# Cross-attention and mixture-of-experts layer: the first layer norm and the gate rows' norm by columns with scalar operands, the centring on ScalarE, and new ticks for attention

### What is the reference?

```python
def layernorm(x): return (x - mean(x)) / sqrt(var(x) + 1e-5)

# first half: cross-attention
t = layernorm(x)                                    # (8, 512, 256)
k, v = split(ctx @ W_src.T + b_src) * mask;  q = (t @ W_tgt.T + b_tgt) * mask
attn = softmax(where(mask == 0, -inf, q @ k.T / sqrt(32)))
x = x + concat([t, attn @ v]) @ W_out.T + b_out
# second half: experts
f = layernorm(x)
scores = sigmoid(l2norm(f) @ l2norm(gate_w).T)      # 16 gates
combine = top-8 scores, divided by their sum, scattered over the 16 experts
y_e = (silu(f @ w_gate[e]) * (f @ w_up[e])) @ w_down[e]
out = x + sum_e combine_e * y_e + shared expert(f)
```

### Which lines change?

The inverse square root of the first norm and of the gate rows works on one column (128x1 or 16x1) at a time, and each Newton step becomes two `tensor_scalar` instructions whose other operands are per-partition scalars; before it was three, with second tensors as operands. A first norm so has 8 + 8 + 32 + 4 = 52 small instructions before the centring, where it had 20. The four centrings of batches 1 to 7 move from VectorE to ScalarE (`x * rstd - mean * rstd`); batch 0 keeps them on VectorE. A semaphore `xn` takes the place of the end of `ln1`. The ticks of attention's steps are set anew (some of them are shown). The second layer norm is as before.

```diff
-N_LN1, N_LN2, N_GROWS, N_GATE = 24, 28, 18, 14
+def rsqrt_steps(columns):
+    return (2 + 3 * 2) * columns
+
+N_SMALL1 = 8 + 8 + rsqrt_steps(4) + 4
+N_LN1, N_LN2, N_GROWS, N_GATE = N_SMALL1 + 4, 28, 3 + rsqrt_steps(1) + 3, 14
...
-        at(t - 3.3, ("turn_x", b, 0))
-        at(t - 3.2, ("hi_x", b, 0))
-        at(t - 2.3, ("lo_x", b, 0))
-        at(t - 1.2, ("turn_x", b, 1))
+        at(t - 3.5, ("turn_x", b, 0))
+        at(t - 2.7, ("hi_x", b, 0))
+        at(t - 2.1, ("lo_x", b, 0))
+        at(t - 1, ("turn_x", b, 1))
...
-                at(t + (3.2, 3.8, 7.6, 11.3, 14.6, 15.7)[3 * a + i], ("e_add", g, a, i))
+                at(t + (2.7, 2.8, 5, 11.3, 14.6, 14.7)[3 * a + i], ("e_add", g, a, i))
...
-        at(t + 20.4, ("attend", g, 1))
+        at(t + 19.7, ("attend", g, 1))
...
             for i, s in enumerate(chain("ln1", N_LN1, c + 1)):
-                at(t + 0.2 + i, s)
+                at(t + 0.3 + 0.45 * i, s)
...
+                elif kind == "ln1" and step[1] > 0 and step[2] >= N_SMALL1:
+                    _, b, i = step
+                    q = i - N_SMALL1
+                    act.wait_ge(sem("ln1"), N_SMALL1 * (b + 1))
+                    act.wait_ge(sem("x_t"), 2 * b)
+                    copy(XN[:, q, :], X1[:, 4 * b + q, :], ACT.Identity, bias=NMR1[:, q:q + 1], scale=RS1[:, q:q + 1]).then_inc(
+                        sem("xn"), 1)
...
+        def rsqrt_columns(dve, done, at, tag, v, w, y, i):
+            c = v.shape[1]
+            a, b = small[tag, "a"], small[tag, "b"]
+            n, q = divmod(i, c)
+            col = slice(q, q + 1)
+            dve.wait_ge(done, at + i - c + 1)
+            if n == 0:
+                ins = dve.engine.tensor_scalar(a[:, col].bitcast(I32), v[:, col].bitcast(I32), 1, None, ALU.arith_shift_right)
+            elif n == 1:
+                ins = dve.engine.tensor_scalar(y[:, col].bitcast(I32), a[:, col].bitcast(I32), -1, RSQRT_SEED, ALU.mult, ALU.add)
+            elif n % 2 == 0:
+                ins = dve.engine.tensor_scalar(b[:, col], y[:, col], y[:, col], w[:, col], ALU.mult, ALU.mult)
+            else:
+                ins = dve.engine.tensor_scalar(y[:, col], b[:, col], 1.5, y[:, col], ALU.add, ALU.mult)
+            ins.then_inc(done, 1)
...
-                    elif i == 8:
-                        dve.wait_ge(done, at)
-                        engine.tensor_scalar(VE1[:, :], MV1[:, :, 1], LN_EPS, None, ALU.add).then_inc(done, 1)
-                    elif i < 20:
-                        rsqrt(dve, done, at, "1", VE1[:, :], RS1[:, :], i - 9)
-                    else:
-                        q = i - 20
-                        dve.wait_ge(done, LN1 * b + 20)
+                    elif i < 12:
+                        dve.wait_ge(done, at + i - 3)
+                        engine.tensor_scalar(VE1[:, i - 8:i - 7], MV1[:, i - 8, 1:2], LN_EPS, None, ALU.add).then_inc(done, 1)
+                    elif i < 16:
+                        engine.tensor_scalar(W1[:, i - 12:i - 11], MV1[:, i - 12, 1:2], LN_EPS, -0.5, ALU.add, ALU.mult).then_inc(
+                            done, 1)
+                    elif i < N_SMALL1 - 4:
                         if b > 0:
-                            dve.wait_ge(sem("x_t"), 2 * b)
+                            dve.wait_ge(sem("xn"), 4 * b)
+                        rsqrt_columns(dve, done, at + 16, "1", VE1, W1, RS1, i - 16)
+                    elif i < N_SMALL1:
+                        q = i - (N_SMALL1 - 4)
+                        dve.wait_ge(done, at + N_SMALL1 - 8 + q + 1)
+                        engine.tensor_scalar(NMR1[:, q:q + 1], MV1[:, q, 0:1], -1.0, RS1[:, q:q + 1], ALU.mult, ALU.mult).then_inc(
+                            done, 1)
+                    elif b == 0:
+                        q = i - N_SMALL1
+                        dve.wait_ge(done, N_SMALL1)
                         engine.tensor_scalar(XN[:, q, :], xs[:, q, :], MV1[:, q, 0:1], RS1[:, q:q + 1], ALU.subtract,
-                                             ALU.mult).then_inc(done, 1)
+                                             ALU.mult).then_inc(sem("xn"), 1)
...
-                        rsqrt(dve, done, i - 1, "g", GN[:, :], GR[:, :], i - 2)
+                        rsqrt_columns(dve, done, 2, "g", GN, GV, GR, i - 3)
```

More of the change, by code:

```diff
@@ L71, in project @@
         if half == 0:
-            at(t + 2.3, ("mask_bias", c))
-        at(t + (1.5 if half == 0 else 0), ("q", p))
+            at(t + 2.7, ("mask_bias", c))
+        at(t + (2.5 if half == 0 else 0.4), ("q", p))
         at(t + 2, ("out_q", p))
-        at(t + 4.8, ("k", p, 0))
-        at(t + 6.8, ("k", p, 1))
+        at(t + 4.6, ("k", p, 0))
+        at(t + 6.4, ("k", p, 1))
         at(t + 4.6, ("hi_q", p))
-        at(t + 5.6, ("hi_k", p))
+        at(t + 6.4, ("hi_k", p))
         at(t + 7.1, ("lo_k", p))
[L80 to L83, removed]
+        at(t + 8.6, ("stack", p, 0))
+        at(t + 13, ("stack", p, 1))
+        at(t + 14, ("bias_row", p))
+        at(t + 14.2, ("stack", p, 2), ("stack", p, 3))
         if half == 0:
-            at(t + 8, ("v", c, 0, 0))
-            at(t + 12.4, ("v", c, 0, 1))
-            at(t + 12.1, ("out_v", c, 0))
+            at(t + 8.4, ("v", c, 0, 0))
+            at(t + 12.2, ("v", c, 0, 1))
+            at(t + 11.9, ("out_v", c, 0))
             return
-        at(t + 7.6, ("y", c, 0, 0))
-        at(t + 8.5, ("out_y", c, 0, 0))
+        at(t + 7.8, ("y", c, 0, 0))
+        at(t + 8.1, ("out_y", c, 0, 0))
         at(t + 9.3, ("y", c, 0, 1))
-        at(t + 10.3, ("out_y", c, 0, 1))
+        at(t + 10.1, ("out_y", c, 0, 1))
         at(t + 12, ("v", c, 1, 0))
         at(t + 13.7, ("v", c, 1, 1))
-        at(t + 13.9, ("out_v", c, 1))
+        at(t + 13.5, ("out_v", c, 1))
     def next_x(b, t):
-        at(t - 3.3, ("turn_x", b, 0))
-        at(t - 3.2, ("hi_x", b, 0))
-        at(t - 2.3, ("lo_x", b, 0))
-        at(t - 1.2, ("turn_x", b, 1))
-        at(t - 2.1, ("hi_x", b, 1))
-        at(t - 0.4, ("lo_x", b, 1))
+        at(t - 3.5, ("turn_x", b, 0))
+        at(t - 2.7, ("hi_x", b, 0))
+        at(t - 2.1, ("lo_x", b, 0))
+        at(t - 1, ("turn_x", b, 1))
+        at(t - 0.9, ("hi_x", b, 1))
+        at(t - 0, ("lo_x", b, 1))
     first = [("first_loads",), ("ones",), *chain("ln1", 8, 0), ("wt_hi",), *[("ctx", 0, k) for k in range(4)],
@@ L111, in attention @@
              ("v", 0, 0, 0), ("q", 1), ("v", 0, 0, 1), ("out_q", 1), ("out_v", 0, 0), ("bias_row", 1)]
-    at(-38.7, *first)
+    at(-41.9, *first)
     for i, s in enumerate(chain("ln1", N_LN1, 1)):
-        at(-25.3 if i < 10 else -14.8 + 0.5 * (i - 10), s)
-    at(-12.8, ("v", 0, 1, 0))
+        at(-26.6 if i < 30 else -14.8 + 0.25 * (i - 30), s)
+    at(-14, ("v", 0, 1, 0))
     at(-12.7, ("v", 0, 1, 1))
-    at(-12.9, ("out_v", 0, 1))
+    at(-15.9, ("out_v", 0, 1))
     at(-12.5, ("bo",))
[L119 to L125, removed]
+    at(-7.5, ("x_bo", 0))
+    at(-7.4, ("load_x", 2), ("load_x", 3))
+    at(-10.7, ("y", 0, 0, 0))
+    at(-7.1, ("out_y", 0, 0, 0))
+    at(-9.3, ("y", 0, 0, 1))
+    at(-6.8, ("out_y", 0, 0, 1))
+    at(-6, ("k", 1, 0))
     at(-5.6, ("k", 1, 1))
-    at(-4.4, ("hi_q", 1), ("x_bo", 1))
-    at(-4.3, ("hi_k", 1))
-    at(-4.5, ("lo_k", 1))
+    at(-7.4, ("hi_q", 1), ("x_bo", 1))
+    at(-4.5, ("hi_k", 1))
+    at(-4.1, ("lo_k", 1))
     for h, t in enumerate((-2, -1, 0, 1)):
@@ L145, in attention @@
             for i in range(3):
-                at(t + (3.2, 3.8, 7.6, 11.3, 14.6, 15.7)[3 * a + i], ("e_add", g, a, i))
+                at(t + (2.7, 2.8, 5, 11.3, 14.6, 14.7)[3 * a + i], ("e_add", g, a, i))
         at(t + 10.6, ("attend", g, 0))
-        at(t + 20.4, ("attend", g, 1))
+        at(t + 19.7, ("attend", g, 1))
         at(t + 20.2, ("out_o", g))
-        at(t + 21.8, ("turn_s", g))
+        at(t + 22.2, ("turn_s", g))
         at(t + 21.6, ("recip", g))
-        at(t + 22.9, ("spread", g))
-        at(t + 25, ("turn_r", g))
-        at(t + 25.5, ("norm_u", g))
+        at(t + 23.1, ("spread", g))
+        at(t + 25.4, ("turn_r", g))
+        at(t + 25.3, ("norm_u", g))
         at(t + 27.2, ("hi_u", g))
@@ L158, in attention @@
             at(t + 31, ("y", g // 2, 1, 1), ("out_y", g // 2, 1, 0))
-            at(t + 31.7, ("out_y", g // 2, 1, 1))
+            at(t + 31.5, ("out_y", g // 2, 1, 1))
     for c in range(1, B):
@@ L169, in attention @@
             for i, s in enumerate(chain("ln1", N_LN1, c + 1)):
-                at(t + 0.2 + i, s)
-            at(t + 25, ("x_bo", c + 1))
+                at(t + 0.3 + 0.45 * i, s)
+            at(t + 24, ("x_bo", c + 1))
         if 4 <= c + 2 < B:
-            at(t + 3.9, ("load_x", c + 2))
+            at(t + 5.9, ("load_x", c + 2))
     for i, s in enumerate(chain("grows", N_GROWS)):
@@ L178, in attention @@
     t = 16 * (NG - 2)
-    at(t + 7.2, ("second_starts",))
+    at(t + 8.4, ("second_starts",))
     at(t + 9.6, ("early_w", 0))
@@ L185, in attention @@
     at(t, ("early_w", 2))
```

(52 more changed lines are left out.)

### What did one profiled run look like?

How to read it: one execution, slowest core, us unless ns; L and a number is a source line. 1 busy time by engine, 2 the same in 40 slices (tenths; PEclk the granted TensorE clock), 3 DMA queues, 4 the chain that set the end, 5 groups by cost and what they waited for, 6 DMA issues and landing times.

```text
span 1128.9 us, 14736 instructions
## 1 busy us (share of the span) xinstructions
PE 1048.3 (93%) x5238; PEld 792.2 (70%) x5238; DVE 732.3 (65%) x1401; ACT 439.0 (39%) x805; POOL 357.9 (32%) x199
## 2 busy tenths in 40 slices
PE   4879999799999998779899999999999999999997
PEld 3646666566666674438788888888888888888885
DVE  6867877987877757738746556556466565565543
ACT  3335465455455555424433232232233322323322
POOL 2458696768696976432410000000000000000000
PEclk9989999899999999879999999999999999999999
DMA  6442424242423224113412112122121121220320
GB/s 223 107 128 55 125 62 118 57 120 55 128 59 102 58 59 111 34 61 105 133 48 81 41 66 77 28 85 75 46 78 56 57 76 38 67 84 20 100 69 19
DMA packets 65609, 87.87 MB, mean 78 GB/s; under 512 B 10656, under 2 KB 31024, under 8 KB 65536
## 3 DMA queue, kind: packets, MB, share of 16 engines
q1 hardware_dynamic: 63936, 85.09, 26.1%
q10 hardware_dynamic: 1600, 1.84, 0.5%
HBM read 56.97 MB, written 4.46 MB: 54 GB/s over the span
## 4 chain that ended last, share of the span: by engine, by line
PE 75%; DVE 17%; ACT 2%; issue 2%; SPq 1%; DMA 1%; POOL 1%; DVEq 0%; ACTq 0%; POOLq 0%
PE ps L604 42%; PE pst L604 16%; PE ps L710 5%; DVE mx L1077 4%; PE ps L683 4%; PE pst L699 3%; PE ps L610 3%; DVE xn L1014 2%; DVE rs L985 1%; DVE rs_b L983 1%; PE ps L717 1%; DVE rs_a L981 1%; DVE ve L1006 1%; DVE k_l L1051 1%; SPq L555 1%
## 5 line engine op out<-in xcount | busy, mean ns | idle before, releaser
L604 PE MATMUL ps<-x_h,weights 128*128 128x512 f32 x1088 | 367.3, 399 | 0.8 <-DVE x L1070 0.8
L604 PEld LDWEIGHTS ps<-x_h,weights 128*128 128x128 f32 x1088 | 206.7, 190 | 50.9 <-DVE x L1070 1.0
L1077 DVE TENSOR_REDUCE mx<-ps 128x1 f32<-128x512 f32 x256 | 172.7, 681 | 87.0 <-PE ps L683 86.6
L604 PE MATMUL ps<-x_l,weights 128*128 128x512 f32 x544 | 215.9, 397 | 0.0
L803 ACT ACTIVATE hh<-qb 128x512 fp32r<-128x512 f32 x136 | 86.0, 632 | 302.5 <-DVE qb L1208 290.2
L604 PE MATMUL pst<-hh,weights 128*128 128x512 f32 x544 | 196.9, 403 | 0.0
L803 ACT ACTIVATE e_buf<-pst 128x512 f32<-128x512 f32 x256 | 147.9, 600 | 119.8 <-PE pst L699 117.0
L1203 DVE TENSOR_TENSOR qb<-ps,sg 128x512 f32<-128x512 f32 x136 | 94.0, 691 | 154.4 <-PE ps L604 150.0
L1262 POOL TENSOR_TENSOR e_sums<-e_sums,e_buf 128x1024 f32<-128x1024 f32 x64 | 153.7, 2401 | 11.2 <-ACT e_buf L803 4.4
L1210 DVE TENSOR_TENSOR hl<-qb,hh 128x512 fp32r<-128x512 f32 x136 | 94.2, 693 | 95.0 <-ACT hh L803 95.0
L683 PE MATMUL ps<-k_stack,q_stack 97*128 97x512 f32 x256 | 114.5, 449 | 25.8 <-DVE mx L1077 24.5
(11 more groups left out here) (140 smaller groups left out, 1410.0 us busy)
## 6 DMA issues: line engine op xcount, KB each, us to landing
cb<-combine_scratch SPq DMA_DIRECT2D x128, 256.0 KB, 3.2
q_stack<-q_h SPq DMA_DIRECT2D x128, 64.0 KB, 2.0
k_stack<-k_h SPq DMA_DIRECT2D x124, 64.0 KB, 2.0
ctx_raw<-in_ctxT SPq DMA_DIRECT2D x7, 1024.0 KB, 5.4
x<-in_x SPq DMA_DIRECT2D x8, 512.0 KB, 6.5
q_stack<-q_l SPq DMA_DIRECT2D x64, 64.0 KB, 2.0
out_x<-ob SPq DMA_DIRECT2D x16, 256.0 KB, 2.3
k_stack<-k_l SPq DMA_DIRECT2D x62, 64.0 KB, 2.0
```

What stands on the lines that cost most here:

```text
L604: ins = engine.matmul(dst, lhsT, rhs, start=start and n == 0, stop=stop and n == len(terms) - 1)
L1077: engine.tensor_reduce(MX[:, g % 2, h // 2, h % 2, q:q + 1], bank(step), AX.X, ALU.max).then_inc(sem("max"), 1)
```

### How long did it take before?

| | us |
|---|---|
| time, median of 3 runs (lowest to highest) | 1133.07 (1130.41 to 1133.38) |
| the profiled execution's own time | 1130.72 |
| its span | 1128.9 |

### What happened to the run time?

New time over old: 0.9702, so faster.

The changed kernel takes 1098.16 us (median of 4 runs, 1096.98 to 1100.27); the kernel before took 1132.33 us in the runs beside it. The ratio is 0.9702, with a 95% interval of 0.968 to 0.9724: 34 us less, more than twice the 14 us forecast. The profiled execution's span went from 1128.9 to 1095.2 us, 33.7 us less.

The account below looks back on a forecast made before the run. TensorE was taken to set attention's pace, waiting for VectorE's row maxima behind held norm instructions. Of 16 + 5 = 21 us, 15 were counted on, less 1: 1133 - 14 = 1119 us, range 1108 to 1131.

Parts of the forecast that it names:

- I read the long ones as held by GpSimd: VectorE's 128x4 products (mean 680 ns) and centrings (1090 ns) in attention were taken as held by GpSimd, busy 41 of 53.7 us.
- The gain of a period: In attention, TensorE's idle time in a batch's period was to fall from 3.4 towards 1 us, up to 2.4 us.
- Number of periods: The gain per period in attention was counted over seven periods, 16 us in all.
- At most 5.8 us a batch: On VectorE, the held 128x4 instructions become 44 single columns of 131 ns each, at most 5.8 us a batch.
- The period with the clock at 0.94 may give back some 5 us: One attention period at clock 0.94, with 39 matmuls fewer, might gain some 5 us more.
- Two thirds of these 21 us: Of the 21 us possible gain in attention, about two thirds, put at 15 us, was counted on.
- Less 1 us for a longer chain in front of the first projection: At the start, a longer chain before the first projection was to cost 1 us.
- The centrings in ScalarE's queue: These or the new ticks might delay exponentials and lower the clock in more periods; two could give 1140 us; slower: 0.08.
- The experts' part: The experts, outside attention, were to stay as they are.

### Why was the prediction right in kind and short in size?

**The main cause.** TensorE's pace in attention was set by VectorE's row maxima, which stood behind norm instructions in VectorE's queue, and those were held by GpSimd's 2.4 us additions until an addition ended, so that a product on 128x4 took about 2.0 us in place of 0.15. The change replaces nearly all of them by instructions that are not held. Shown by cutting the additions to 2 of 512 columns: so cut, the kernel before takes 1081.4 us and the changed one 1082.2 us, while with the full additions they are 34 us apart (1132.3 and 1098.2 us). This reading was in the prediction ("I read the long ones as held by GpSimd"), and it held.

The forecast was 14 us, added up from 16 for TensorE's idle time in attention, 5 for a stretch at a lower clock, 6 off as a discount and 1 off for a longer start. What the profiled executions show for these terms is 22.8, 6.7, nothing off, and 4.3 gained; the rest of the span lost 0.1 us. The terms are taken one by one. (A period is the time of one batch in attention, from VectorE's multiplication by the reciprocal softmax sums, `norm_u`, to the one two groups later.) The sum is also loose in its rounding: 7 times 2.4 is 16.8, and two thirds of 21 are 14 and not 15; that moves the forecast by less than 2 us.

**The gain of a period: 2.4 us was forecast, 4.55 us was measured.** This is the step that failed first of all. I took the idle share of TensorE in a stretch of 60 us around the last batch, 1.06 us, as the measure of what can be won: 3.4 us of idle time down to 1 us. The stretch still held the end of the last norm; the period without a norm idles for 0.50 us, and the changed kernel's for 0.47. And idle time is not all that a wait costs: for the same 305 matmuls TensorE's busy time fell from 50.34 us in 53.70 to 48.68 us in 49.15. So 1.7 us of the 4.55 us were hidden in "busy", and 2.9 us in idle time. My reading is that a matmul behind a wait has nothing ahead of it to overlap with, so that its exposed part counts as busy: the period before has 7 waits of TensorE, the one after 2, and in the full period a matmul takes 160 ns on average, where one behind a wait for a maximum is recorded with 487 ns in the mean. No run tests that reading by itself. The right measure was in the trace before: a period with a norm took 53.70 us, the one without 48.36 us for 300 matmuls, which is about 49.2 us for 305 (an estimate). That comparison would have given about 4.5 us.

**Number of periods: seven were counted, five were there.** Of the seven periods after the first `norm_u`, five carry a first norm: 5 times 4.55 us is 22.8 us, where 7 times 2.4 us gave 16. The other norms come before the first `norm_u`. That the count was too high hid part of the error in the gain of a period; this was luck.

**"At most 5.8 us a batch" for the single columns.** They took 7.3 us of VectorE in a period. The price of 131 ns was read from an instruction whose scalars are constants; with one per-partition scalar a column took 205 ns, with two 266. The 128x4 form had taken 8.9 us, so this part of VectorE's work shrank by only 1.6 us. What changed is the longest of these instructions, behind which a maximum can stand: 0.27 us in place of 2.0. That fits what the parts are worth: putting the 128x4 form back cost 21 us, putting the centrings back, 4.9 us of work a period before, only 8 us.

**"The period with the clock at 0.94 may give back some 5 us".** The size was near, but the cause behind it was not named. Periods 2 and 3 gained 6.7 us beyond the 4.55 us of the others, and what lies in them is the gate rows' norm: with the new ticks alone in the kernel before they still took 57.35 and 59.18 us where the others took 53.3, and with the first norm's 128x4 form put back in the changed kernel, the gate rows staying by columns, 53.0 and 53.76 us where the others took 52.8. In the kernel before, the 16x1 instructions were held up to 2.0 us (at 206.35, 212.98, 215.33 and 217.88 us) about where TensorE waited and its granted clock was 0.83 in slices of 10 us (200 to 210 and 220 to 230 us), at the lower of its two levels for a part of each; after, the clock is 1.00 in both periods. How much of the 6.7 us is the wait and how much the lower clock was not separated. The clock can be at most some 3.5 us of it: it was 0.97 over the 57.34 and the 58.54 us, and the missing 0.03 of them is 3.5 us (an estimate).

**"Two thirds of these 21 us".** The discount took 6 us off and had no row behind it. It was to cover what the new instructions and ScalarE's centrings might cost; they cost nothing that shows in a period: 49.15 us with the change, and 49.3 us in the kernel before with the additions cut.

**"Less 1 us for a longer chain in front of the first projection".** The chain is longer, and by more: TensorE's wait for the first centrings grew from 12.3 to 16.7 us, 4.4 us. Where the additions were cut, and hardly a hold was left to take away, the first `norm_u` came 3.1 us later with the change. With the full additions it came 4.3 us earlier (94.11 us against 98.44), since the norms of batches 1 and 2, which come before it, were held as well: with the 128x4 form put back it came at 99.03 us. So the term put a price on the chain and left out the gain beside it; its sign was wrong. The granted clock of this first stretch was 0.93 before and 0.98 after, and its part in the 4.3 us was not separated.

**The centrings in ScalarE's queue**, the forecast's way to a slower end, did not delay the exponentials: TensorE's wait for them went from 11.0 to 9.1 us, although one centring takes 601 ns there. The experts' part, forecast as unchanged, was 1.5 us longer in the profiled execution.

**Which part is worth what.** Put back one at a time in the changed kernel (1098.2 us), the first norm's 128x4 form cost 21 us (1119.4 us), the centrings on VectorE 8 us (1106.5 us), the old ticks 5 us (1103.1 us). With the gate rows' 6.7 us that is more than 34 us: the parts overlap. The new ticks alone, in the kernel before, gave nothing (ratio 0.9985, 0.9965 to 1.0005).

### What carries over to other kernels?

When small instructions of VectorE have a mean far over their size, look at least, median and greatest: two clusters, with the ends of the long ones on the ends of GpSimd's instructions, say that they are held, and a form with one tensor and per-partition scalars, by columns, may cost more instructions and still win. What counted here was not VectorE's busy time but the longest piece that an urgent instruction can stand behind. Price a wait of TensorE by the time between two equal landmarks, with and without the suspect, and not by TensorE's idle time; count the matmuls between the landmarks, so that the work is the same. When the question is what holds an instruction, cut the suspect's work instead of only moving the victim: if the change is then worth nothing, as here, the cause is settled.

### What did the runs show of the hardware?

A one-column `tensor_scalar` with per-partition scalars was never held beside GpSimd's additions (272 ns at most of 96, of which 41 started during an addition), while `tensor_scalar` on 128x4 was: 1.9 us in the median of 8, and 0.16 us in the mean with the additions cut. The Trainium skill, "VectorE: DVE Perf Modes", section "Mode 2×_2P — use both read ports for one tensor", says that a `tensor_scalar` with source and destination in SBUF can read its one tensor through both ports, float32 too, if the outermost non-unit dimension is even (or odd and equal for both). That agrees with the hold at 128x4. No run here shows what else decides it. The source view of the kernel before:

```profile
L1006 DVE TENSOR_SCALAR ve<-mv x8: 171/1934/1962, 7.4 to 344.4; 128x4 f32<-128x4 f32 x8
```

A column costs more alone: with two per-partition scalars 266 ns against some 150 ns for an unheld 128x4 product. What made them cheap here is that they do not wait, and that four of them overlap: at the start of the changed kernel eleven lots of four followed each other at 0.22 to 0.73 us a lot.

On ScalarE a centring of 128x256 with both bias and scale per partition took 601 ns in the mean, as long as an exponential of twice the size, 128x512, in the same profile (`e_buf`, 598 ns, from PSUM).
